# Masks on GpSimd, the product with the values one step later, outputs stored in eight pieces

**Profile.** One profiled execution on the slowest core, in us unless ns is written; L12 is line 12 of the kernel. 1 busy time (PEld: TensorE's weight loads), 2 busy tenths in 40 slices (PEclk: granted clock), 3 DMA queues, 4 the chain that ended last, 5 costly groups with the idle time before them and its releaser, 6 DMA issues.

```text
span 1649.4 us, 31248 instructions
## 1 busy us (share of the span) xinstructions
PE 1541.9 (93%) x8710; PEld 1245.6 (76%) x8711; DVE 1141.7 (69%) x2485; ACT 754.5 (46%) x2298; POOL 410.1 (25%) x441
## 2 busy tenths in 40 slices
PE   4999999986999999979999999999999998989998
PEld 3566666655777777768888888888888887878886
DVE  2667767776488888877777777777777777443353
ACT  2235656651465556544444444444444444323331
POOL 3012222217166666631111111111111111100000
PEclk9999999997999999989999999999999999999999
DMA  5414666337434355537787878787878785434421
GB/s 197 153 58 165 215 237 216 102 115 224 165 97 128 102 172 172 169 113 234 226 281 229 284 231 286 235 283 231 289 243 290 233 290 195 148 116 129 140 70 52
DMA packets 208858, 309.71 MB, mean 188 GB/s; under 512 B 19827, under 2 KB 159635, under 8 KB 204004
## 3 DMA queue, kind: packets, MB, share of 16 engines
q1 hardware_dynamic: 173284, 193.00, 36.6%
q0 software_dynamic: 24528, 84.78, 16.0%
q10 hardware_dynamic: 10928, 30.54, 4.7%
HBM read 249.79 MB, written 58.46 MB: 187 GB/s over the span
## 4 chain that ended last, share of the span: by engine, by line
PE 51%; DMA 2%; issue 1%; SPq 1%; DVE 1%; ACT 0%; POOL 0%; ACTq 0%; DVEq 0%
PE ps L1074 13%; PE ps L1056 7%; PE ps L1065 6%; PE ps L1057 6%; PE ps L1110 4%; PE ps L1112 4%; PE ps L1111 4%; PE ps L1076 3%; DMA cache<-in_k_pages 2%; PE ps L1066 2%; SPq L383 1%; PE ps L1182 0%; PE ps L1169 0%; PE ps L1170 0%; PE ps L1144 0%
## 5 line engine op out<-in xcount | busy, mean ns | idle before, releaser
L768 ACT ACTIVATE p_all<-p_all,negmax 128x544 f32<-128x544 f32 x256 | 191.7, 749 | 343.8 <-DVE negmax L1514 343.7
L1074 PEld LDWEIGHTS ps<-stage,cache 128*128 128x128 f32 x2048 | 248.5, 191 | 63.4 <-DVE stage L1531 24.0
L1074 PE MATMUL ps<-stage,cache 128*128 128x128 f32 x2048 | 275.5, 277 | 16.4 <-issue 12.7
L579 POOL DMA_INDIRECT cache<-in_v_pages,value_rows x120 | 112.6, 938 | 546.8 <-PE ps L1076 469.3
L1514 DVE CUSTOM_DVE_ANT_0 p_all<-ps,mask_all 128x544 f32<-128x544 f32 x256 | 185.0, 723 | 24.8 <-PE ps L1057 7.2
L1056 PE MATMUL ps<-cache,q_all 128*128 128x288 f32 x512 | 168.0, 410 | 3.3 <-DMA cache<-in_k_pages 2.6
L1001 PE MATMUL ps<-w_hi,x_hi 128*128 128x512 f32 x384 | 159.0, 414 | 6.2 <-DVE x_lo L1441 5.2
L1367 DVE TENSOR_TENSOR w_lo<-cache,w_hi 128x1024 fp32r<-128x1024 f32 x94 | 114.7, 1221 | 59.3 <-ACT w_hi L629 57.5
L1065 PE MATMUL ps<-ident,p_all 128*128 128x128 f32 x1024 | 153.7, 273 | 2.1 <-DVE p_all L1522 2.1
L1057 PE MATMUL ps<-cache,q_all 128*128 128x256 f32 x512 | 153.2, 381 | 0.0
L1003 PE MATMUL ps<-w_hi,x_lo 128*128 128x512 f32 x384 | 151.5, 395 | 0.0
(11 more groups left out here) (231 smaller groups left out, 3116.1 us busy)
## 6 DMA issues: line engine op xcount, KB each, us to landing
cache<-in_k_pages SPq DMA_DIRECT2D x512, 128.0 KB
cache<-in_experts SPq DMA_DIRECT2D x16, 1536.0 KB, 7.2
rope_dram<-stage SPq DMA_DIRECT2D x80, 256.0 KB, 2.5
q_all<-rope_dram SPq DMA_DIRECT2D x32, 512.0 KB
arena<-o_dram SPq DMA_DIRECT2D x30, 448.0 KB, 3.9
routed_dram<-arena ACTq DMA_DIRECT2D x47, 256.0 KB, 2.0
wstage<-in_wqkv SPq DMA_DIRECT2D x11, 1024.0 KB, 5.4
o_dram<-acc ACTq DMA_DIRECT2D x4, 2048.0 KB, 12.1
```

What stands on the lines that cost most here:

```text
L768: nc.scalar.activation(p_sb[n % RING][:, :], p_sb[n % RING][:, :], ACT.Exp, bias=negmax[:, n % RING:n % RING + 1], scale=-1.0, accum_out=r ...
L1074: mm(bank(6)[:, 0:P], v_sb[slot][:, c, hk * D:(hk + 1) * D], pt_sb[n % 2][:, c * P:(c + 1) * P], start=c == 0, stop=False)
```

**Timings so far.**

| | kernel before |
|---|---|
| profiled execution, device time | 1651.09 us |
| its span | 1649.4 us |
| TensorE (PE) busy | 93% of the span |
| VectorE (DVE) busy | 69% |
| ScalarE (ACT) busy | 46% |
| GpSimd (POOL) busy | 25% |
| from 800 to 900 us, in attention: PE, DVE, ACT, POOL busy | 98.70, 77.64, 48.35, 15.69 us of 100 |
| same stretch: granted clock, busy share of the DMA engines, rate | 1.00, 0.78, 255 GB/s |

**Task.**

```python
valid_c = jnp.arange(L)[None, :] < cache_seqlens[:, None]
valid = jnp.concatenate([valid_c, jnp.ones((bsz, seqlen), dtype=bool)], axis=1)
...
scores = jnp.einsum('bqhd,bkhd->bhqk', q, k_all) * SCALE
scores = jnp.where(valid[:, None, None, :], scores, -1e+30)
probs = jax.nn.softmax(scores, axis=-1)
o = jnp.einsum('bhqk,bkhd->bqhd', probs, v_all)
o = o.reshape(bsz, seqlen, HQ * D)
return jnp.einsum('bse,de->bsd', o, Wo)
```

**Change tried.** Three things are edited. GpSimd makes the masks, after it has issued the gathers of the same sequence; VectorE waits for the mask in the first step of a sequence. TensorE multiplies with the values of step i - 1 in step i, after the transposes of step i and the scores of step i + 2; VectorE copies that output out in step i as well. ScalarE stores a group's outputs in eight pieces of four heads each, spread over the steps of the next group, in place of one store.

```diff
@@ GpSimd
+            def make_mask(b, slot):
+
+                if b >= 2:
+                    pool.wait_ge(masked_max, (b - 1) * HK)
+                nc.gpsimd.tensor_scalar(mask[slot][:, :], keyidx[:, :], seq_f[:, b:b + 1], MASKED, ALU.is_ge, ALU.mult)\
+                    .then_inc(mask_ready, 1)
+
+            pool.wait_ge(consts_in, N_CONST * DMA)
+            pool.wait_ge(sq_done, ROPE_BLK * G * REP)
+            make_mask(0, 0)
+            make_mask(1, 1)
             for b in range(2, NB):
                 gather_values(b, b % 2)
+                make_mask(b, b % 2)
@@ ScalarE
-            def store_heads(g, s):
+            def store_heads(g, s, part_of):
 
                 act.wait_ge(ot_ready, g * STEPS + STEPS)
-                to = o_dram[g] if isinstance(g, int) else o_dram[bass.ds(g, 1)].rearrange("o d h t -> (o d) h t")
-                act.dma_start(to, ot_buf[s]).then_inc(o_stored[s], DMA)
+                heads_of = slice(part_of * REP, (part_of + 1) * REP)
+                act.dma_start(o_dram[g, :, heads_of, :], ot_buf[s][:, heads_of, :]).then_inc(o_stored[s], DMA)
...
                     exponential(g * STEPS + (n + 2), n + 2)
-                    if n == 1:
-                        store_heads(g - 1, 1 - s)
+                    if n % 3 == 2 and n < 3 * HK:
+                        store_heads(g - 1, 1 - s, n // 3)
...
-                if n == 1:
-                    store_heads(G - 2, 0)
-                if n in (5, 7):
-                    first_heads((n - 5) // 2)
+                if 2 <= n < 2 + HK:
+                    store_heads(G - 2, 0, n - 2)
+                if n in (12, 13):
+                    first_heads(n - 12)
@@ TensorE
             def p_transpose(i, n):
                 pe.wait_ge(p_ready, i + 1)
+                if i >= 1:
+                    pe.wait_ge(pt_dve, i)
+                    pe.wait_ge(pt_act, i)
...
+            def attention_step(i):
+                p_transpose(i, i)
+                if i + 2 < G * STEPS:
+                    b, hk = divmod(i + 2, HK)
                     if hk == 0:
-                        pe.wait_ge(v_in[j % 2], g * (2 * DMA) + (j // 2 * DMA + V_FIRST))
-                        if not first or j >= 2:
-                            pe.wait_ge(gathered_in[j % 2], (g * 2 + j // 2) * (LC * DMA))
-                    values(i, n, j % 2, hk, first and n == 0)
+                        pe.wait_ge(kq_in[b % 2], (b // 2 + 1) * KQ_DMA)
+                    pe.wait_ge(masked_max, i + 1)
+                    scores(i, b % 2, hk)
+                if i >= 1:
+                    values(i - 1)
...
+            for i in range(G * STEPS):
+                attention_step(i)
+            values(G * STEPS - 1)
@@ VectorE
-            def make_mask(b, slot):
-                length = seq_f[:, b:b + 1] if isinstance(b, int) else seq_f[:, bass.ds(b, 1)]
-                nc.vector.tensor_scalar(mask[slot][:, :], keyidx[:, :], length, MASKED, ALU.is_ge, ALU.mult)\
-                    .then_inc(mask_ready, 1)
-                dve.wait_ge(mask_ready, b + 1)
-
             def mask_max(i, n, slot, first=False):
+                if i % HK == 0:
+                    dve.wait_ge(mask_ready, i // HK + 1)
                 dve.wait_ge(scores_done, i + 1)
...
-                    if n == 0:
+                    if n == 1:
                         dve.wait_ge(*stored)
-                    ot_out(i, j, hk, s)
+                    if i >= 1:
+                        ot_out(i - 1, (i - 1) % STEPS // HK, (i - 1) % HK, (i - 1) // STEPS % 2)
```

More of the change, by code:

```diff
@@ L778, in pt_out @@
                 nc.scalar.activation(ptn_sb[n % 2][0:S, :], bank(5)[0:S, 2 * P:3 * P], ACT.Copy).then_inc(pt_act, 1)
-            def store_heads(g, s):
+            def store_heads(g, s, part_of):
                 act.wait_ge(ot_ready, g * STEPS + STEPS)
-                to = o_dram[g] if isinstance(g, int) else o_dram[bass.ds(g, 1)].rearrange("o d h t -> (o d) h t")
-                act.dma_start(to, ot_buf[s]).then_inc(o_stored[s], DMA)
+                heads_of = slice(part_of * REP, (part_of + 1) * REP)
+                act.dma_start(o_dram[g, :, heads_of, :], ot_buf[s][:, heads_of, :]).then_inc(o_stored[s], DMA)
             def first_heads(h):
                 for s in range(2):
-                    act.wait_ge(o_stored[s], 4 * DMA)
+                    act.wait_ge(o_stored[s], 4 * HK * DMA)
                 act.dma_start(o_raw[h].rearrange("p (g t) -> p g t", g=G - 1),
@@ L810, in _ @@
                 exponential(n + 2, n + 2)
-            act.sem_inc(o_stored[1], DMA)
+            act.sem_inc(o_stored[1], HK * DMA)
             def attention_group(g, s):
@@ L1066, in p_transpose, with values @@
                 transpose(bank(5)[0:S, 2 * P:3 * P], p[:, L:LK], ident[:, :]).then_inc(pt_done, 1)
-            def values(i, n, slot, hk, first=False):
+            def values(i):
+                (b, hk), n, slot = divmod(i, HK), i % 2, i // HK % 2
+                if hk == 0:
+                    pe.wait_ge(v_in[slot], b // 2 * DMA + V_FIRST)
+                    if b >= 2:
+                        pe.wait_ge(gathered_in[slot], b // 2 * (LC * DMA))
                 pe.wait_ge(pt_dve, i + 1)
                 pe.wait_ge(pt_act, i + 1)
-                if not first:
+                if i >= 1:
                     pe.wait_ge(ot_ready, i)
@@ L1079, in _ @@
             KQ_DMA, V_FIRST = (NPP + 2) * DMA, (NPP + 1) * DMA
[L1081 to L1091, removed]
-                    if hk == 0:
-                        pe.wait_ge(v_in[j % 2], g * (2 * DMA) + (j // 2 * DMA + V_FIRST))
-                        if not first or j >= 2:
-                            pe.wait_ge(gathered_in[j % 2], (g * 2 + j // 2) * (LC * DMA))
-                    values(i, n, j % 2, hk, first and n == 0)
+            def attention_step(i):
+                p_transpose(i, i)
+                if i + 2 < G * STEPS:
+                    b, hk = divmod(i + 2, HK)
+                    if hk == 0:
+                        pe.wait_ge(kq_in[b % 2], (b // 2 + 1) * KQ_DMA)
[3 more added lines that the diff above has]
+                    values(i - 1)
             pe.wait_ge(rstage_ready, ROPE_BLK * G)
@@ L1555, in attention_group @@
                     if n + 2 < STEPS or not final:
[L1556 to L1559, removed]
-                    if n == 0:
+                        mask_max(i + 2, n + 2, (n + 2) // HK % 2, first and n + 2 < RING)
+                    if n == 1:
                         dve.wait_ge(*stored)
-                    ot_out(i, j, hk, s)
+                    if i >= 1:
+                        ot_out(i - 1, (i - 1) % STEPS // HK, (i - 1) % HK, (i - 1) // STEPS % 2)
                     if final and n in (18, 22):
                         head_low((n - 18) // 4, (n - 18) // 4)
-            make_mask(0, 0)
             mask_max(0, 0, 0, first=True)
@@ L1571, in _ @@
             for g in range(1, G - 1):
-                attention_group(g, g % 2, (o_stored[g % 2], (g + 1) // 2 * DMA))
-            attention_group(G - 1, 1, (o_stored[1], G // 2 * DMA), final=True)
+                attention_group(g, g % 2, (o_stored[g % 2], (g + 1) // 2 * (HK * DMA)))
+            attention_group(G - 1, 1, (o_stored[1], G // 2 * (HK * DMA)), final=True)
+            ot_out(G * STEPS - 1, BG - 1, HK - 1, 1)
             for h in range(2):
```

**Estimate beforehand.** The prediction took TensorE to bound the kernel in attention. From 1650.5 us it took 21.7 for masks and 2 for key waits, and added 1 for transfers and VectorE beside GpSimd: about 1628 us, range 1619 to 1638.

**Effect.** Change in run time: -1.7%.

| | kernel before | changed kernel |
|---|---|---|
| time, median | 1650.28 us (4 runs, 1648.3 to 1650.97) | 1621.09 us (4 runs, 1617.5 to 1623.75) |
| ratio to before, 95% interval | | 0.9827 [0.9811, 0.9842] |
| span of the profiled run | 1649.4 us | 1620.2 us |
| first copy of transposed probabilities to the start of attention's last output copy | 731.76 to 1422.76, 691.0 us | 732.43 to 1393.62, 661.2 us |

What follows compares the result with a forecast made beforehand.

Steps and rivals of the forecast that it cites:

- TensorE bounds attention, and an ordinary step stays at 2.58 us: Attention: TensorE busy 98.70 of 100 us, VectorE 77.64; ordinary step stays 2.58 us, since the same TensorE instructions run.
- A mask costs the path 0.70 us, 31 times, 21.7 us: Attention, once in 8 steps: VectorE's mask makes two steps take 5.86 us instead of 5.16; 31 masks inside steps.
- The change removes it twice over,: Attention's mask cost, 21.7 us: the mask leaves VectorE, and the product with the values uses copies a step old.
- Waits for keys, 2 us counted: Attention: storing in pieces may remove key waits, 3.2 us in 400 us, about 5 us overall; 2 us counted.
- The last step, under 1 us, and not in the sum: End of attention: the last step's copy wait is hidden too, a gain under 1 us.
- 1 us off for DMA and for VectorE beside GpSimd: Attention: same transfers in shorter time, busy share 0.78 already, and VectorE slowed beside GpSimd; 1 us lost for both.
- the rival with late keys in every sequence, 1676 us: Attention: faster steps and spread small stores make keys 1.6 us late per sequence, 48 us more; slower by over 0.2%: 0.04.

**Why the prediction was right, and where it was off.**

Forecast were 1628 us, 1619 to 1638, and faster; measured were 1621.09 us, 0.9827 of before. The main cause of the gain is the order on TensorE: with the product with the values one step later alone, the kernel took 1620.86 us, 0.9825 of before. With the masks on GpSimd alone it took 1639.79 us, with the stores in pieces alone 1647.14 us, and with the later product and the pieces but the masks still on VectorE 1621.61 us. Behind the later product the other two parts are worth nothing that can be measured.

**TensorE bounds attention, and an ordinary step stays at 2.58 us.** Right: eight steps take 20.63 us after the change, with the mask steps among them.

**A mask costs the path 0.70 us, 31 times, 21.7 us.** The size was right: 15.2 us in 27 first long steps, 4.0 us in 28 steps after them, and some 2.1 us at three sequences where a longer wait covered the mask's make 21.3 us, all given back. (The first long step of one more sequence falls among the splits of the last group.) The reason was wrong in two places. First, the prediction let TensorE's product with the values wait 0.69 us for a late copy of VectorE, as the profile's label says. That copy ran from 1007.47 to 1007.89, and the load began only at 1008.64. ScalarE's timeline of the kernel before shows what it waited for:

```profile
1004.17 0.75 ACT L768 ACTIVATE p_all<-p_all,negmax 128x544 f32<-128x544 f32 x1 [1.32 <-DVE negmax L1514]
...
1007.31 0.75 ACT L768 ACTIVATE p_all<-p_all,negmax 128x544 f32<-128x544 f32 x1 [1.88 <-DVE negmax L1514]
...
1008.06 0.36 ACT L777 ACTIVATE stage<-ps 128x256 f32<-128x256 f32 x1
1008.32 0.25 ACT L778 ACTIVATE ptn_sb<-ps 32x128 f32<-32x128 f32 x1
```

VectorE had enough idle time for the mask itself: its copy started 2.59 us after the last one, on time. But the mask stood ahead of the maximum, so the exponential began 0.56 us late (1.88 for 1.32), ScalarE's own copies queue behind the exponential, and the last ended at 1008.57, 0.07 us before the load. In an ordinary step soon after, the same 0.07 us lie between them (1016.46 and 1016.53). The code has two waits ahead of the load, one for VectorE's copy and one for ScalarE's. The Trainium skill, in "Perfetto Trace Analysis", section "Identifying Dependency Chains", says that an instruction which waits for several engines may have further wait instructions in front of it, and tells the reader to look at which semaphores it waits for. Here the label names VectorE, and the 0.07 us point to ScalarE. Second, the 0.14 us of the second long step do not belong to the mask. With the masks on GpSimd alone they stay (4.5 us in 28 steps). It is the step in which TensorE also waits for the loaded and gathered values of a new sequence, just ahead of the product; with the product a step later this wait costs nothing. That those waits are the cause is read from the code and the place; it was not isolated.

**The change removes it twice over,** by the mask's move and by the later product. Right for the first long step only: the later product alone removes both long steps, the mask's move alone removes 15.2 of the 19.2 us in the steps that hold nothing but a mask. The later consumer gave slack to each late producer here, whichever engine made it late.

**Waits for keys, 2 us counted.** Right in size: the steps around the two waits lost 3.5 us, of which 1.4 are masks, so 2.1 us. The 5 us that the prediction held possible came from taking 3.2 us in 400 us for the rate of all attention, but these 3.2 us are all that TensorE's weight loads waited for keys between 740 and 1425 us. With the stores in pieces alone the two waits went; with the gathers one step later alone and the single store in place they went as well. Keys, values and the store moved at once at both: 2 MB stores were issued at 907.15 and 1164.70, they took 13.5 and 12.0 us, and the waits ended at 919.49 and 1176.93. That either relief is enough is what one trace of each kernel shows; the times, 1647.14 and 1646.83 us against 1649, can't confirm it.

**The last step, under 1 us, and not in the sum.** The last distance gave back 0.7 us, and the extra product behind the last copy took 1.0 us. The term failed by leaving out the rest of the last group. First, ScalarE stood still there until the 2 MB store had landed, and then issued the first loads for the head products: it idled 1.91 us ahead of its copies, TensorE idled 2.16 us ahead of the load behind them, and the steps around the two loads lost 2.7 us, of which 0.7 is a mask. These 2.0 us are gone with the product one step later alone, with the single store and the loads where they were. Second, the splits: ScalarE and VectorE split the first operands of the head products between their attention work. ScalarE's timeline of the kernel before:

```profile
1392.07 0.61 ACT L797 ACTIVATE wo_hi<-arena 128x512 fp32r<-128x512 f32 x1
1392.59 0.93 ACT L798 ACTIVATE o_hi<-arena 128x896 fp32r<-128x896 f32 x1
1393.43 0.36 ACT L777 ACTIVATE stage<-ps 128x256 f32<-128x256 f32 x1
1393.70 0.25 ACT L778 ACTIVATE ptn_sb<-ps 32x128 f32<-32x128 f32 x1
```
```profile
1394.01 0.97 PEld L1074 LDWEIGHTS ps<-stage,cache 128*128 128x128 f32 x8 [1.50 <-issue]
```

The splits delay ScalarE's copies, and TensorE's load starts behind them after 1.50 us of idling. The steps with splits lost 5.1 us before and 1.8 us after, 3.3 us that the prediction didn't have. What stays is a wait that the order can't hide, for the probabilities themselves, here in the changed kernel:

```profile
1372.41 0.42 PEld L1080 LDWEIGHTS ps<-ident,p_all 128*128 128x128 f32 x4 [0.54 <-DVE p_all L1531]
```

At the other end of attention the first distance has no product in it any more, which gives 0.7 us.

**1 us off for DMA and for VectorE beside GpSimd.** Neither is seen in the changed kernel's steps. The busy share of the DMA engines rose from 0.80 to 0.84 between 1000 and 1100 us, and no wait for keys came of it, so the rival with late keys in every sequence, 1676 us, stayed away. VectorE's normalising instructions last 0.50 us in all but 4 of 256 cases. VectorE is slowed beside GpSimd in the kernel before and, more, in the one with the masks on GpSimd alone, but by the issue of gathers and not by masks (last section).

The sum is then 21.3 (masks) + 2.1 (keys) + 2.0 (first loads) + 3.3 (splits) + 0.7 (others) + 1.4 (two ends) - 1.0 (extra product) = 29.8 us, which is the 691.0 less 661.2 us between the two traces. The forecast took off 22.7 us. Of the 7.1 us between, 2.0 are the first loads, 3.3 the splits and 1.0 what was taken off for nothing; the small terms make the rest. That the forecast still lay within its range owes something to the width of the range: 5.3 us came from work of the last group that it did not see.

**What to carry to other kernels.**

When a saturated engine consumes what two other engines have only just made, let it consume one step later before moving work off those engines: here the reordering alone gave all of the gain, and it also absorbed delays that nobody had counted (splits, ScalarE's wait for a store, waits for a new sequence's data, and, through later gathers, DMA traffic). When a profile names one releaser for a wait on several, read in the code what it waits for, and compare the end of each candidate with the start of the waiting instruction; a candidate that had long ended is not the cause. Read the start of each long step by itself: two steps of like length had different causes here. And count the distances of one repeated instruction over the whole stage, not over a window, since rare long steps make up much of the loss.

**What the runs showed of the hardware.**

**GpSimd beside VectorE.** A 128x544 mask takes GpSimd 2.10 us where VectorE takes 0.50. Between 740 and 1360 us of the changed kernel, the 29 normalising instructions of VectorE that overlap a GpSimd mask last 0.51 us on average, one of them 0.72, and the 150 that overlap neither a mask nor the issue of a gather last 0.50. One such pair, GpSimd's timeline and then VectorE's:

```profile
1007.63 2.10 POOL L590 TENSOR_SCALAR mask_all<-keyidx,seq_f 128x544 f32<-128x544 f32 x1
```
```profile
1008.06 0.15 DVE L1529 RECIPROCAL rowsum<-rowsum 128x1 f32<-128x1 f32 x1
1008.25 0.50 DVE L1531 TENSOR_SCALAR p_all<-p_all,rowsum 128x544 f32<-128x544 f32 x1
1008.82 0.72 DVE L1523 CUSTOM_DVE_ANT_0 p_all<-ps,mask_all 128x544 f32<-128x544 f32 x1
```

VectorE's instruction starts and ends inside GpSimd's, at its ordinary place and length. The Trainium skill, in "SBUF — State Buffer", section "Who interferes with whom", says that a `tensor_scalar` of VectorE in a mode that uses two ports and a GpSimd instruction exclude each other, and that the later one is blocked until the first has ended. If VectorE's instruction is in that mode, it would have to stand until 1009.73 here. The measurement does not show it, though a profile's spans on GpSimd are rough.

Two other meetings of the engines do show. The last mask of the changed kernel took 3.56 us in place of 2.10, 1.46 us more, and in that time VectorE ran two splits:

```profile
1358.40 3.56 POOL L590 TENSOR_SCALAR mask_all<-keyidx,seq_f 128x544 f32<-128x544 f32 x1
```
```profile
1358.39 0.68 DVE L1549 TENSOR_TENSOR wo_lo<-arena,wo_hi 128x512 fp32r<-128x512 f32 x1
1358.99 1.08 DVE L1550 TENSOR_TENSOR o_lo<-arena,o_hi 128x896 fp32r<-128x896 f32 x1
```

The very first mask, beside a `TENSOR_TENSOR` of 0.69 us on VectorE, took 2.66 us. The other masks between them took 2.10 to 2.18 us. And in the kernel before 26 of VectorE's 256 normalising instructions last 0.63 to 0.72 us in place of 0.50; all 26 overlap GpSimd's issue of a gather and start some 0.5 us into it. With the gathers one step later alone one is left (0.62 us). In the kernel before this costs the steps next to nothing. With the masks on GpSimd alone it becomes 0.73 or 0.74 us and goes with steps of 2.65 us.

**The clock at the start of attention.** Between 716 and 718 us of the kernel before TensorE does next to nothing (0.06 us of weight loads), by 720 us its granted clock is 0.50, the lower of its two levels (1.2 GHz), and it stays there until about 729 us. In the kernel with the pieces alone it was 0.50 from 718 to 734 us, into the first steps, and the second copy came 4.72 us after the first; in the kernel before that distance was 2.61. So 2.1 us between these two traces come from the clock at the start of attention, and not from a step with a store.

**A label at the start.** The page of the changed kernel lets VectorE wait 4.2 us for GpSimd's first masks:

```profile
727.86 0.72 DVE L1523 CUSTOM_DVE_ANT_0 p_all<-ps,mask_all 128x544 f32<-128x544 f32 x1 [4.23 <-POOL mask_all L590]
```
```profile
726.60 1.06 PE L1069 MATMUL ps<-cache,q_all 128*128 128x256 f32 x2
```

By the code this instruction waits for the first mask only, and that one had ended at 725.61:

```profile
722.95 2.66 POOL L590 TENSOR_SCALAR mask_all<-keyidx,seq_f 128x544 f32<-128x544 f32 x1
```

The second mask ended at 727.80, right ahead of VectorE's start, and isn't what it waits for: nearness alone can mislead. The first scores end at 727.66, 0.20 us ahead, and VectorE's last work of the stage before starts 4.92 us ahead of this instruction both here (722.94) and in the kernel before (722.27 to 727.19). The start is later by what came before attention, and the masks cost nothing there.
